# Expert blocks: the high part of the hidden values is copied by VectorE instead of ScalarE

**Profiler page.** How to read it: one execution, slowest core, us unless ns; L and a number is a source line. 1 busy time by engine, 2 the same in 40 slices (tenths; PEclk the granted TensorE clock), 3 DMA queues, 4 the chain that set the end, 5 groups by cost and what they waited for, 6 DMA issues and landing times.

```text
span 321.3 us, 5554 instructions
## 1 busy us (share of the span) xinstructions
PE 290.2 (90%) x1705; PEld 239.7 (75%) x1705; DVE 230.3 (72%) x526; ACT 172.1 (54%) x334; POOL 155.8 (48%) x161
## 2 busy tenths in 40 slices
PE   8899999669698898998989999989989899989975
PEld 7577778447486685887978999978788677777864
DVE  5899778973948778345666776677878477688773
ACT  4776677304163232325887899876777742232320
POOL 4644441101187777777772000576556176727700
PEclk9999999969989999999999999999999999999998
DMA  7962999900023222634899887999998435534521
GB/s 253 418 241 91 381 403 391 361 3 0 1 89 110 98 100 98 233 110 163 250 338 297 276 268 244 294 316 316 314 294 258 133 106 192 178 136 126 165 82 65
DMA packets 42444, 65.81 MB, mean 205 GB/s; under 512 B 4272, under 2 KB 28208, under 8 KB 42416
## 3 DMA queue, kind: packets, MB, share of 16 engines
q1 hardware_dynamic: 35984, 48.50, 43.7%
q0 software_dynamic: 6144, 16.79, 16.3%
q10 hardware_dynamic: 288, 0.16, 0.2%
HBM read 28.74 MB, written 36.70 MB: 204 GB/s over the span
## 4 chain that ended last, share of the span: by engine, by line
PE 46%; DVE 30%; DMA 8%; issue 7%; ACT 7%; DVEq 1%; SPq 0%; ACTq 0%
PE first_ps L301 6%; PE first_ps L306 6%; PE first_ps L302 6%; PE turn_ps L443 5%; DMA y_rows<-hid 4%; DVE hid L838 4%; DVE hid_lo L845 3%; ACT hid_hi L620 3%; PE x_ps L473 3%; PE out_ps L301 3%; DVE out_sb L892 2%; PE out_ps L302 2%; PE out_ps L306 2%; PE x_ps L474 2%; DVE x L747 2%
## 5 line engine op out<-in xcount | busy, mean ns | idle before, releaser
L1048 POOL DMA_INDIRECT rows<-x2T,slot_u x64 | 64.0, 1000 | 26.7 <-issue 19.0
L620 ACT ACTIVATE hid_hi<-hid 128x512 fp32r<-128x512 f32 x32 | 20.2, 631 | 69.7 <-DVE hid L838 69.7
L301 PE MATMUL first_ps<-x_hi,ws_hi 128*128 128x512 f32 x128 | 52.1, 407 | 3.0 <-ACT x_hi L572 1.1
L306 PE MATMUL first_ps<-x_lo,ws_hi 128*128 128x512 f32 x128 | 50.8, 397 | 0.9 <-DVE x_lo L755 0.9
L302 PE MATMUL first_ps<-x_hi,ws_lo 128*128 128x512 f32 x128 | 50.5, 395 | 0.0
L1056 POOL DMA_INDIRECT w_sb<-y_rows,slot_u x16 | 15.5, 969 | 45.0 <-DMA y_rows<-hid 37.9
L869 DVE TENSOR_TENSOR x_lo<-turn_ps,x_hi 128x512 fp32r<-128x512 f32 x46 | 31.5, 684 | 5.1 <-ACT x_hi L628 5.0
L613 ACT ACTIVATE hid<-first_ps 128x512 f32<-128x512 f32 x32 | 19.0, 593 | 29.6 <-PE first_ps L306 29.6
L838 DVE TENSOR_TENSOR hid<-hid,first_ps 128x512 f32<-128x512 f32 x32 | 21.8, 681 | 17.4 <-PE first_ps L306 9.8
L864 DVE CAST x_hi<-we 128x512 fp32r x46 | 20.0, 435 | 17.6 <-issue 12.8
L301 PEld LDWEIGHTS first_ps<-x_hi,ws_hi 128*128 128x128 f32 x128 | 24.5, 191 | 10.6 <-DVE hid L838 3.4
(11 more groups left out here) (152 smaller groups left out, 704.9 us busy)
## 6 DMA issues: line engine op xcount, KB each, us to landing
rows<-out_sb SPq DMA_DIRECT2D x2, 5888.0 KB, 27.1
y_rows<-hid SPq DMA_DIRECT2D x46, 256.0 KB, 3.0
xs_hi<-rows SPq DMA_DIRECT2D x24, 256.0 KB, 3.6
xs_lo<-rows SPq DMA_DIRECT2D x22, 256.0 KB, 3.8
out_dram<-out_sb SPq DMA_DIRECT2D x15, 256.0 KB, 2.3
x<-in_x_dram SPq DMA_DIRECT2D x7, 512.0 KB, 8.2
x<-in_w_dram SPq DMA_DIRECT2D x3, 512.0 KB, 9.7
x2T<-in_w_dram SPq DMA_DIRECT2D x3, 512.0 KB, 11.3
```

Of the source, the lines that this page charges most:

```text
L301: mmul(out_ap, hi_l, hi_r, start=start, stop=False)
L306: return mmul(out_ap, hi_l, lo_r, start=False, stop=stop)
L620: A(hid_hi[:, r, :], hid[:, r, :], ACT.Copy).then_inc(hi_done, 1)
L1048: G.indirect_dma_start(rows[h], bass.IndirectOffsetOnAxis(ap=slot_u[h][j][:, at:at + 1], axis=0), x2T[h][:, at, :], None).then_inc(scatter ...
```

**Timings so far.**

| What | Value |
| --- | --- |
| time, median of 3 (lowest, highest) | 321.52 us (321.04, 323.01) |
| the profiled execution: its time, and its span in the trace | 323.12 us, 321.3 us |
| PE busy | 290.2 us, 90% |
| DVE busy | 230.3 us, 72% |
| ACT busy | 172.1 us, 54% |
| POOL busy | 155.8 us, 48% |
| mean granted TensorE clock | 0.979 of full speed |

**Task.**

```python
x = x + _L0_cond_ref(x, cond_1024, L0_cond_weight)
# in _L1_cond_ref, N = 4096 tokens, E = 8 experts, TOP_K = 2
s = jax.nn.sigmoid(x_flat @ router_w.T + t_bias_flat)
_, topk_idx = jax.lax.top_k(s + router_bias, TOP_K)
s_sel = jnp.take_along_axis(s, topk_idx, axis=1)
gates = s_sel / (jnp.sum(s_sel, axis=1, keepdims=True) + EPS)
combine = jnp.sum(gates[:, :, None] * jax.nn.one_hot(topk_idx, N_EXPERTS), axis=1)
shared_out = jnp.einsum('nh,dh->nd', jax.nn.silu(x_flat @ sw1.T) * (x_flat @ sw3.T), sw2)
H = jax.nn.gelu(jnp.einsum('nd,ehd->enh', x_flat, rw1), approximate=False)
O = jnp.einsum('enh,edh->end', H, rw2)
routed_out = jnp.einsum('end,ne->nd', O, combine)
out = (shared_out + routed_out) / (N_SHARED + TOP_K)
```

**Patch.** The copy that makes `g_hi` from `g_sb` (128 partitions x 256 elements) leaves the list of ScalarE and stands in that of VectorE, ahead of the subtraction that reads it. VectorE now waits for the gelu, and for the second matmuls of two blocks before, makes the copy, waits for its end and subtracts. As `DVE_HI` is `NB` (46), all blocks take the new path. No other instruction moves.

```diff
+DVE_HI = NB
...
                 A(g_sb[b % 2], h_ps[b % 2], ACT.Gelu).then_inc(gelu_done, 1)
+                if b < DVE_HI:
+                    return
                 act.wait_ge(gelu_done, b + 1)
-                if b >= 2:
-                    act.wait_ge(y_mm, b - 1)
-                else:
-                    act.wait_ge(b_done, GB + 2 * SU)
+                act.wait_ge(g_hi_done, b)
+                act.wait_ge(y_mm, b - 1)
                 A(g_hi[b % 2], g_sb[b % 2], ACT.Copy).then_inc(g_hi_done, 1)
...
             def expert_lo(b):
+                if b < DVE_HI:
+                    dve.wait_ge(gelu_done, b + 1)
+                    if b >= 2:
+                        dve.wait_ge(y_mm, b - 1)
+                    V.tensor_copy(g_hi[b % 2], g_sb[b % 2]).then_inc(g_hi_done, 1)
                 dve.wait_ge(g_hi_done, b + 1)
                 V.tensor_tensor(g_lo[b % 2], g_sb[b % 2], f32(g_hi[b % 2]), ALU.subtract).then_inc(g_lo_done, 1)
```

**After the run.** Change in run time: +3.0%.

The time went from 322.24 us (median of 4, 321.04 to 323.01) to 332.19 us (median of 4, 328.93 to 333.79): a ratio of 1.030, 95% interval 1.021 to 1.039. The profiled execution took 331.86 us, with a span of 330.1 us. A ratio in this document is formed within one session (median of the kernel before 323.61 us with the first four experiments, 323.00 us with the last two) and leaves out executions in a slower state, over 1.5% above the fastest of their kernel, so it is not the quotient of the printed medians.

What follows compares the result with a forecast made beforehand. VectorE's round was taken to slow the blocks before the mixing and set the pace in it: 2 to 3 us plus 5.6 less 1 to 2 us, in sum 6 to 7 us, giving 328 us, between 321.5 and 333.5.

Steps and rivals of the forecast that it cites:

- VectorE sets the pace in the mixing: In some 17 mixing blocks VectorE already sets the pace, so the copy is added nearly whole: 17 x 0.33 = 5.6 us.
- a single round between two weight copies: In the mixing, two weight copies 2.53 us apart with a mix between; VectorE idles only 0.28 us there.
- the step that priced what is added: On VectorE, per block: the copy at 0.25 to 0.3 us, about 0.33 us with the handoff to the subtraction.
- the copy and its handoff: On VectorE, the moved copy plus the handoff to the subtraction that waits for it: about 0.33 us per block.
- the read of the expert's number: Before each weight copy VectorE's list stands still for the register read: 0.3 to 0.4 us in its round.
- the two stretches: Some 28 blocks before the mixing lose 2 to 3 us; some 17 mixing blocks lose 5.6 less 1 to 2 us.
- 5.6 less 1 to 2: In the mixing, 17 x 0.33 = 5.6 us added, less 1 to 2 us of waits for ScalarE that the copy swallows.
- ScalarE's relief buys little: In the expert blocks, ScalarE's gain buys little, as its high part was waited for only 2.3 us in all.
- The way to the other side: Copy disappears in VectorE's waits, blocks run at TensorE's 1.9 us: 3 to 4 us saved, near 318; over 1% faster: 0.1.

Runs made afterwards that it cites:

- the first four experiments: Kernel before plus a waited-for spare copy, 330.86 us; without any such copy, 322.51 us. The change without the register read, 325.95 us; in mixing blocks only, 331.0 us.
- the last two: Kernel before plus a spare copy on VectorE not waited for, 324.29 us; kernel before plus one more VectorE wait for itself, without copy, 327.67 us.

**Why the prediction was right in its outcome, and where a step of it was wrong.**

**The outcome.** The forecast was 328 us, between 321.5 and 333.5, slower by over 1% with a chance of 0.65. The kernel took 332.19 us, 3.0% more than before (2.1 to 3.9%). That the time came out no further off is in part luck: the expert blocks lost 11.3 us in the profiled executions, where 6 to 7 were forecast, and the end of the kernel, which the change doesn't touch, ran 1.9 us shorter. In its last 20 us TensorE's granted clock was 0.91 before and 1.00 after; whether that is the reason is open.

**The main cause.** VectorE now has, besides the copy, a wait for its own copy, and it is this wait that makes the copy dear. That much is shown by two runs. With the same 46 copies on VectorE, of no use to anyone and waited for like those of the change, the kernel took 330.86 us, 3.0% more than before (1.7 to 4.2%). With the copies kept and only the wait for their end gone, it took 324.29 us, 0.2% more than before (-0.2 to 0.7%). How the wait costs time is read from the traces, above all of the mixing blocks: VectorE no longer reads the next expert's number into a register ahead of time, under the operations before, and the weight copy that needs the number starts later.

**Half right: VectorE sets the pace in the mixing.** The forecast said that the last blocks, where VectorE also mixes, would take the added time nearly whole, since VectorE hardly idled there. With the change in these blocks alone the kernel took 331.0 us, which can't be told from the whole change, and in the change their stretch grew from 42.82 to 50.23 us. But VectorE's work alone did not set the pace: the useless copies that nobody waits for lengthened this stretch by 0.95 us only. The forecast had judged by a single round between two weight copies, 2.53 us long with a mix in it; the 11 such rounds take 2.50 to 3.66 us, 2.83 in the mean.

**Wrong: the step that priced what is added.** The forecast took 0.33 us per block, the copy and its handoff, and held the read of the expert's number as a fixed 0.3 to 0.4 us in every round. The copy's size was right (0.300 us), and its price was not: alone it costs 0.2% of the time. The read was not fixed: before, 5 of the 17 weight copies behind the first mix followed VectorE's operation before them with a gap under 0.2 us, as the read had run under earlier operations; after, none did, and the mean gap went from 0.22 to 0.55 us. One more wait of VectorE for itself in the kernel before, without any copy, took the time to 327.67 us, 1.1% more (0.0 to 2.3%).

**How the sizes add up.** From the first to the last of these 17 weight copies there are 16 rounds of VectorE, 5 without a mix and 11 with one. Their lengths in the traces, added up (the useless copies are those of the main cause):

| Kernel | 5 rounds without a mix, us | 11 rounds with a mix, us |
| --- | --- | --- |
| before | 6.43 | 31.17 |
| after | 11.68 | 33.96 |
| useless copies, waited for | 11.56 | 33.18 |
| useless copies, not waited for | 7.77 | 31.18 |
| the wait alone | 9.89 | 30.60 |

The 5 rounds without a mix are those in which the read ran ahead before. They take two thirds of the growth of these rounds, 5.25 of 8.04 us: 1.34 us come with the copy alone and 3.46 with the wait alone, nearly the whole. In the 11 rounds with a mix the read couldn't run ahead even before, as the second operation of a mix waits for the first; it starts 0.04 us after that operation in the kernels before and after. Neither the copy nor the wait alone lengthens these rounds, both together do, by 2.0 us with the useless copies and 2.8 us in the change. That VectorE had time to spare there, enough for either and not for both, fits these sums and is not shown. Ahead of the 12 weight copies that follow a mix the read also took longer, 0.56 us in the mean against 0.35, and the gaps grew by 2.2 us; why, no run isolates.

**Mis-sized: the two stretches.** Forecast were 2 to 3 us ahead of the mixing and 3.6 to 4.6 in it (5.6 less 1 to 2); the traces have 3.9 and 7.4. Ahead of the mixing the loss is not in the gaps ahead of the weight copies: their mean went from 0.47 to 0.42 us. VectorE's shortest round there is now 2.0 us, where it was 1.3, and the median went from 1.99 to 2.13; so VectorE, one may argue, can no longer catch up after a delay. Here too the copy without the wait cost less (1.5 us) than with it (3.5 us), and the wait alone 0.5 us.

**Right: ScalarE's relief buys little.** With the copy left out on both engines the kernel took 322.51 us, 0.2% more than before (-0.4 to 0.7%). ScalarE then waits 25.6 us for stores of output rows. The way to the other side that the forecast gave, that the copy would vanish in VectorE's waits, is what the copy did for the most part once it wasn't waited for; but even then the blocks ran no faster than before.

**Open.** Not tried was the change with the read put earlier in VectorE's list, which would test the lost start ahead by itself. Leaving the read out, with the weights of a fixed expert, gave 325.95 us, 1.1% over the time before (0.0 to 2.2%); but that also takes away reads that stood bare before the change, so how much of the loss is the read's later start, and how much the copy and its wait without it, these runs don't settle. How far VectorE's stream runs ahead, and past which waits, they don't say beyond this case.

**What to carry to other kernels.**

When an operation moves to another engine, price the wait that comes with it, not only its duration: here a copy cost 0.2% of the time without a wait for its end, and 3.0% with one. If something that the instruction stream itself must do comes next (a register read, here 0.3 us at least and in the mixing blocks often twice that), it may no longer be done ahead, under the work before: in these traces the read never started before an operation that waited for one of VectorE's own just ahead of it. Look in the timeline for rounds in which such a step takes no time at all, because those are what a new wait can take away; rounds that have such a wait already have less to lose. And judge whether an engine sets the pace by all its rounds, not by one.

**What the runs showed of the hardware that was not expected.**

The read of one number into a register of VectorE took 0.299 us at best, 0.314 in the median and 1.005 at most in the kernel after (44 reads, 150 to 260 us), and three more steps of the stream, of 0.19, 0.02 and 0.06 us, follow before the weight copy starts. In its mixing blocks, from 225 to 250 us, the median was 0.599 us; what makes it longer there no run isolates.

In the groups by line the price of VectorE's wait for itself doesn't stand with the operation that waits, the subtraction, which idled 1.3 us over 38. It stands with the next weight copy (16.3 us over 37), under "issue" (13.6 us) or under TensorE's matmul, for which the read also waits (2.7 us).
